# Probabilities times v as 12 products a batch instead of 20, with four splits moved between engines and new orders

## The chip, the cores and the metric

The kernel runs as one program on the 8 NeuronCores of one Trainium2 chip (two dies, cores 0 to 3 and 4 to 7). The metric is the device time in microseconds of the slowest core. Every core runs the whole front of the network on all 64 batches, and only the last part (from the final layer norms on) on its own 8.

## What is computed

```python
def _L0_gnn_ref(h, W, adj):                    # B 64, N 128, D 128, 4 heads of 32
    q, k, v = (qkv[0], qkv[1], qkv[2])         # qkv = h @ W, split by head
    scores = einsum('bhid,bhjd->bhij', q, k) / sqrt(HEAD_DIM) + mask
    attn = softmax(scores, axis=-1)
    out = einsum('bhij,bhjd->bhid', attn, v)
...
x = _layernorm(x + _L0_gnn_ref(x, L0_gnn_W, adj))             # attention
x = _layernorm(x + _L1_gnn_ref(x, L1_gnn_W, adj, L1_gnn_bias))  # three neighbour sums, mixed by W
x = _layernorm(x + _L2_gnn_ref(x, adj, ...))   # sums, 256 hidden channels, two batch norms
x = _layernorm(x + _L3_gnn_ref(x, adj, ...))   # two graph layers, LSTMs over windows of 1 to 4
```

Only the first block, and the work around it that shares its engines, is touched by the change.

## The kernel before

The 64 batches go in 16 groups of 4. For a group, `queries` and `keys` (TensorE) multiply the weights by xt, which is held as a high part `xt_hi` and a remainder `xt_lo` (three products each, line 594), into PSUM banks R0 and R1. Each result is again split into a high part and a remainder, `q_parts` and `k_parts`, and DMAs issued by SyncE (`lay_queries`, `lay_keys`, L516) lay these out as `q_pairs` and `k_head`. `values` (L732) makes v, which is kept in three bf16 parts, `v_first`, `v_second` and `v_third`.

For a batch, `scores` (L692) fills a bank; VectorE adds the mask and takes the row maximum (`masked_max`, L995); ScalarE takes the exponent (`exp`, L830); TensorE transposes it by head (L630); ScalarE writes the high part of the scaled probabilities (`probs_high`, L785) and VectorE the remainder (`probs_low`, L924). `attend` (L642) is the product of the probabilities and v: for each of 4 heads, five products of 34 columns (32 of v, one of ones for the row sum, one spare), the high probabilities with v's three parts and the low with two, all summed in one stretch of bank OB. VectorE takes the reciprocal of the row sums (`attention_scale`, L933) and multiplies (`attention_out`, L942). The next `attend` waits for `attention_out`, since OB is one bank.

The later blocks of older groups run between these: `aggregate` (L594 with adj), `mix` (L621), `neighbours` (L659) and `hidden` (L594 with w1t) on TensorE, with their evacuations (`sums_out` L791, `agg_high` L805, `hidden_out` L812, `x2_apply` L822) on ScalarE, sums and statistics (L912, L918, L962, L983) on VectorE, and the small arithmetic of the layer norms (L1085 to L1144) on GpSimd.

What sets the order is a table for each engine, written out by hand: `FILL_*` for the first groups, `TURN_*` repeated for groups 5 to 13 (a **turn** is one pass of that table: one group's work of each kind), `DRAIN_*` for the last. An engine takes its stages strictly in the order of its table and waits on semaphores in them. The numbers in a table are the batch or group relative to the turn.

In the kernel before, the splits stand like this. k: ScalarE writes the high part (`k_high`, L872) and a full copy (`k_full`, L876), and GpSimd subtracts the two (`k_low`, L1165). xt: ScalarE writes the high part (`xt_high`, L893), GpSimd the remainder (L1197). q: as k (L863, L867, L1160).

`keep_clock` (L95) issues products of 512 columns on an idle operand, whose results nobody reads, where TensorE would stand idle: 16 at the very start (`CLOCK_SETUP`), and so many ahead of the stages named in `CLOCK_GAPS`. SyncE loads the inputs, and in its turn -1 (t.c == -1), just behind the layout of group 0, the first two groups of x, `w_l1`, `w1t`, `bn1p`, `w2t`, `bn2p`, `wg` and `lstm_b` (L576 to L581). The product with v, as it stands:

```python
terms = [(p, v) for p, last in ((probs_hi, 3), (probs_lo, 2)) for v in range(last)]
for h in range(HEADS):
    for k, (p, v) in enumerate(terms):
        mm = pe.matmul(OB[:, h * VW:(h + 1) * VW], p[:, b % 2, h * N:(h + 1) * N],
                       v_parts[:, group % 2, v, vb, h * VW:(h + 1) * VW],
                       start=(k == 0), stop=(k == len(terms) - 1))
```

## Time and profile before

| | us |
|---|---|
| median of 3 runs | 383.65 (383.48 to 384.74) |
| the profiled execution, its own time | 381.99 |
| its span on the slowest core (core 5) | 380.3 |
| spans of the 8 cores | 377.5 to 380.3 |

| engine | busy us, share of the span |
|---|---|
| TensorE products | 360.0 (95%) |
| ScalarE | 315.0 (83%) |
| VectorE | 270.3 (71%) |
| GpSimd | 230.3 (61%) |

A time is that of the slowest core. The profile is of one execution: its own time is 1.7 us over its span and 1.7 us under the median of the runs. A busy time in the profile is the union of the instructions' durations; since an engine starts its next instruction before the last one has ended, what an instruction costs in a row of back-to-back work is the step from its start to the next start, which is less than its duration.

### The profile page before, as it was taken

Reading aid. Unit: us, or ns where it says so; the run is one execution under the profiler, and the core shown is the slowest. Engines: PE = TensorE matmul, PEld = TensorE weight load, DVE = VectorE, ACT = ScalarE, POOL = GpSimd, SP = SyncE. Lnnn points to the kernel's source line nnn. Section 1 sums busy time; section 2 is a strip of 40 time slices with the busy share of each in tenths; the row PEclk is TensorE's granted clock in tenths of the full one; section 3 lists DMA queues with packets and bytes.
Section 4 is the critical chain, followed back from the end, with each engine's and each line's share of the span. In section 5 each row is a group of like instructions: output and inputs, shape, how many; then the busy total and the mean of one; then the engine's idle time right before and its main releaser. Section 6 shows DMA issues by size and latency. Waiting matters only on the chain. (4 is left out here: it accounts for less than half of the span.)

```text
span 380.3 us, 10464 instructions; the slowest of 8 cores (377.5 to 380.3 us)
## 1 busy us (share of the span) xinstructions
PE 360.0 (95%) x3332; PEld 307.6 (81%) x3332; DVE 270.3 (71%) x1343; ACT 315.0 (83%) x788; POOL 230.3 (61%) x348
## 2 busy tenths in 40 slices
PE   8789899999999999999999999999979988999993
PEld 3377689899999999999999999988834436879992
DVE  6456778779788788887887878877655446357765
ACT  2368999999999999999999999895859844577772
POOL 6174799989898988988889898679600004000002
PEclk9969999999999999999999999999999999999999
DMA  3884754562644636536355355100023000000001
GB/s 90 197 212 95 188 144 96 140 141 69 155 104 122 142 86 150 120 99 161 88 137 112 102 126 121 48 2 3 1 88 135 0 0 2 0 3 0 2 1 55
DMA packets 38280, 33.60 MB, mean 88 GB/s; under 512 B 4177, under 2 KB 29650, under 8 KB 38098
## 3 DMA queue, kind: packets, MB, share of 16 engines
q1 hardware_dynamic: 37346, 32.22, 34.0%
q10 hardware_dynamic: 880, 0.72, 0.6%
q8 instruction: 27, 0.44, 0.5%
q14 instruction: 27, 0.22, 0.2%
HBM read 11.43 MB, written 0.52 MB: 31 GB/s over the span
## 5 line engine op out<-in xcount | busy, mean ns | idle before, releaser
L830 ACT ACTIVATE work_a<-work_a 128x128 f32<-128x128 f32 x256 | 83.6, 431 | 1.2 <-DVE work_a L995 1.2
L995 DVE CUSTOM_DVE_ANT_0 work_a<-bank,mask 128x128 f32<-128x128 f32 x256 | 58.8, 286 | 22.5 <-PE bank L630 13.4
L621 PE MATMUL bank<-w_l,work_a 128*128 128x128 f32 x384 | 54.1, 278 | 0.0
L621 PEld LDWEIGHTS bank<-w_l,work_a 128*128 128x128 f32 x384 | 49.1, 191 | 1.3 <-ACT work_a L791 0.4
L924 DVE SCALAR_TENSOR_TENSOR probs_lo<-bank,probs_hi 128x512 f16<-128x512 f32 x64 | 43.0, 672 | 8.2 <-ACT probs_hi L785 8.1
L692 PE MATMUL bank<-k_head,q_pairs 128*128 128x256 f32 x256 | 44.7, 299 | 3.2 <-DMA q_pairs<-q_parts 2.4
L785 ACT ACTIVATE probs_hi<-bank 128x512 f16<-128x512 f32 x64 | 40.0, 626 | 4.3 <-PE bank L630 4.1
L692 PEld LDWEIGHTS bank<-k_head,q_pairs 128*128 128x128 f32 x256 | 36.7, 193 | 5.6 <-DMA q_pairs<-q_parts 2.8
L630 PE MATMUL bank<-ident,work_a 128*128 128x128 f32 x256 | 39.6, 278 | 1.1 <-DVE probs_lo L924 0.6
L642 PEld LDWEIGHTS bank<-v_parts,probs_hi 128*128 128x128 f16 x768 | 37.4, 96 | 2.5 <-issue 0.9
L642 PE MATMUL bank<-v_parts,probs_hi 128*128 128x34 bf16 x768 | 39.1, 178 | 0.3 <-DVE probs_lo L924 0.2
L642 PE MATMUL bank<-v_parts,probs_lo 128*128 128x34 bf16 x512 | 37.1, 177 | 0.0
L1087 POOL TENSOR_TENSOR work_a<-work_a,neg_half_wide 128x4 f32<-128x4 f32 (+1 forms) x34 | 33.2, 977 | 2.7
L630 PEld LDWEIGHTS bank<-ident,work_a 128*128 128x128 f32 x256 | 30.1, 143 | 4.0 <-ACT work_a L830 3.1
L791 ACT COPY work_a<-bank 128x384 f32<-128x384 f32 x64 | 32.5, 508 | 0.8 <-PE bank L594 0.5
L1135 POOL TENSOR_TENSOR x_lo<-work_a,x_hi 128x256 fp32r<-128x256 f32 x32 | 23.1, 735 | 15.1 <-ACT x_hi L799 15.0
L1752 POOL TENSOR_TENSOR ln_ve<-ln_mv,eps_wide 128x4 f32<-128x4 f32 x2 | 0.4, 202 | 51.1 <-DVE ln_mv L1730 51.1
L642 PEld LDWEIGHTS bank<-v_parts,probs_lo 128*128 128x128 f16 x512 | 30.9, 96 | 0.0
L1120 POOL TENSOR_SCALAR work_a<-work_a 128x128 f32<-128x128 f32 x64 | 27.8, 448 | 3.4 <-POOL work_a L1087 2.6
L912 DVE BATCH_NORM_STATS2 work_a<-work_a 128x6 f32<-128x128 f32 x128 | 27.9, 279 | 1.9 <-POOL work_a L1129 1.7
L822 ACT ACTIVATE work_a<-work_a 128x128 f32<-128x128 f32 x64 | 26.9, 517 | 2.7 <-POOL work_a L1107 2.5
L1300 PE MATMUL bank<-work_b,w2t 128*128 128x512 f32 x64 | 27.7, 594 | 1.2 <-ACT work_b L1282 1.2
(184 smaller groups left out, 976.6 us busy)
## 6 DMA issues: line engine op xcount, KB each, us to landing
k_head<-k_parts SPq DMA_DIRECT2D x64, 128.0 KB, 2.6
q_pairs<-q_parts SPq DMA_DIRECT2D x62, 128.0 KB, 2.3
work_a<-in_xt SPq DMA_DIRECT2D x16, 256.0 KB, 3.3
work_a<-in_x SPq DMA_DIRECT2D x16, 256.0 KB, 3.5
k_head<-k_parts SPq DMA_DIRECT2D x60, 64.0 KB, 2.1
lstm_w<-in_lstm_w SPq DMA_DIRECT2D x1, 2048.0 KB, 8.7
out<-fin SPq DMA_DIRECT2D x2, 256.0 KB, 2.0
k_head<-k_parts ACTq DMA_DIRECT2D x4, 64.0 KB, 2.9
```

The lines of the kernel that those rows point to most:

```text
L621: mm = pe.matmul(z_bank(y)[:, b * D:(b + 1) * D], agg3[:, b % 2, k * N:(k + 1) * N], w_l1[:, k, :], start=(k == 0), stop=(k == 2))
L630: mm = pe.transpose(PTB[:, h * N:(h + 1) * N], scores[:, b % 2, h * N:(h + 1) * N], ident[:])
L642: mm = pe.matmul(OB[:, h * VW:(h + 1) * VW], p[:, b % 2, h * N:(h + 1) * N], v_parts[:, group % 2, v, vb, h * VW:(h + 1) * VW], start=(k = ...
L692: mm = pe.matmul((S0, S1)[b % 2][:, 2 * pair * N:2 * (pair + 1) * N], q_pairs[:, par, pair, slot * N:(slot + 1) * N], k_head[:, par, part, ...
L785: act.mul(probs_hi[:, b % 2, :], PTB[:], PROB_SCALE).then_inc(pt_hi, 1)
L791: act.copy(agg3[:, y % 2, :], y_bank(y)[:, 0:3 * N]).then_inc(y_out, 1)
L830: e = act.activation(scores[:, b % 2, cols], scores[:, b % 2, cols], ACT.Exp, bias=neg_max[:, b % 2, h:h + 1], scale=-1.0)
L912: dve.bn_stats(ln_st[:, i, b, :], src[:, b * D:(b + 1) * D]).then_inc(stat_sem, 1)
L924: dve.scalar_tensor_tensor(probs_lo[:, b % 2, :], PTB[:], PROB_SCALE, probs_hi[:, b % 2, :], ALU.mult, ALU.subtract).then_inc(pt_out, 1)
L995: op = dve.tensor_tensor_reduce(scores[:, b % 2, cols], (S0, S1)[b % 2][:, cols], mask[:], -1.0, 3.0e38, ALU.add, ALU.min, neg_max[:, b % ...
L1087: pool.tensor_tensor(ln_rs[:, i, at], ln_rs[:, i, at], neg_half[:, at], ALU.pow).then_inc(done, 1)
L1120: op = pool.tensor_scalar(x1_of(pc)[:, cols], attn[:, pc.par, cols], neg_mean[:, 0, b:b + 1], ln_rs[:, 0, b:b + 1], ALU.add, ALU.mult)
```

## The change

Seven things change together.

1. `attend` makes three products for each head: the high probabilities with v's first two parts side by side (68 columns), the high probabilities with the third part, added to the second half (34 columns), and the low probabilities with the first two parts (68 columns). That is 12 a batch instead of 20, and the same 680 columns. The result stands in two halves for each head.
2. `attention_scale` gets a `tensor_reduce` on VectorE that adds the two halves (256 values in, 128 out, both in bank OB) behind the reciprocal; `attention_out` reads its result.
3. `k_full` on ScalarE is gone; `k_low` moves from GpSimd to VectorE and reads bank R1.
4. `xt_high` moves from ScalarE to GpSimd, just ahead of `xt_low` there.
5. All order tables are new.
6. The loads of x and of the weights that SyncE issued in turn -1 are issued in turn 0 (x, `w1t`, `bn1p`, `w_l1`) and turn 1 (the rest).
7. `CLOCK_SETUP` is 10 instead of 16; `CLOCK_GAPS` gets entries ahead of `attend` 0 (4) and `anorm_t` 0 (5) and loses the one ahead of `aggregate` 62 (5).

```diff
-        CLOCK_SETUP = 16
+        CLOCK_SETUP = 10
...
+        CLOCK_GAPS = {("values", 0): (YB, 14), ("queries", 1): (YB, 4), ("attend", 0): (ZB, 4), ("anorm_t", 0): (ZB, 5),
+                      ("transpose", 3): (YB, 5), ("transpose", 5): (YB, 5)}
...
-                    if t.c == -1:
+                    if t.c == 0:
 
                         for g in range(2):
                             sp.dma_start(xg[:, g, :], io["x"][:, g * T:(g + 1) * T]).then_inc(xg_ld[g], 16)
...
                     for h in range(HEADS):
-                        for k, (p, v) in enumerate(terms):
-                            mm = pe.matmul(OB[:, h * VW:(h + 1) * VW], p[:, b % 2, h * N:(h + 1) * N],
-                                           v_parts[:, group % 2, v, vb, h * VW:(h + 1) * VW],
-                                           start=(k == 0), stop=(k == len(terms) - 1))
+                        head = slice(h * VW, (h + 1) * VW)
+                        both, second = (OB[:, (2 * h + k) * VW:(2 * h + 2) * VW] for k in range(2))
+                        first_parts = v_parts[:, group % 2, 0:2, vb, head]
+                        high, low = (p[:, b % 2, h * N:(h + 1) * N] for p in (probs_hi, probs_lo))
+                        pe.matmul(both, high, first_parts, start=True, stop=False)
+                        pe.matmul(second, high, v_parts[:, group % 2, 2, vb, head], start=False, stop=False,
+                                  skip_group_check=True)
+                        mm = pe.matmul(both, low, first_parts, start=False, stop=True)
                     mm.then_inc(av_mm, 1)
...
-                    elif stage == "k_full":
-                        need(act, k_mm, at + 1)
-                        need(act, k_lo_done, at)
-                        act.copy(k_full, R1[:]).then_inc(k_out, 1)
...
-                        dve.reciprocal(recip, by_head(OB)[:, :, HD]).then_inc(av_recip, 1)
+                        dve.reciprocal(recip, by_head(0)[:, :, HD]).then_inc(av_recip, 1)
+                        dve.tensor_reduce(head_sums,
+                                      OB[:, 0:HEADS * 2 * VW].rearrange("p (h k v) -> p h v k", k=2, v=VW)[:, :, 0:HD, :],
+                                      AX_X, ALU.add).then_inc(av_sum, 1)
```

Of the order tables, three places. On TensorE at the start of the program, ahead of the first scores (L95 is the idle product, L701 `queries` 0, L713 `keys` 0, L731 and L732 `values`), the kernel before has:

```order
L95 MATMUL bank<-idle_operand 128x512 x16
L701 MATMUL bank<-work_a,wqkv 128x512
L713 MATMUL bank<-work_a,wqkv 128x512
L95 MATMUL bank<-idle_operand 128x512 x14
L732 MATMUL bank<-wqkv,work_a 128x128 x4
```

and the changed one:

```order
L95 MATMUL bank<-idle_operand 128x512 x10
L713 MATMUL bank<-work_a,wqkv 128x512
L701 MATMUL bank<-work_a,wqkv 128x512
L95 MATMUL bank<-idle_operand 128x512 x14
L731 MATMUL bank<-wqkv,work_a 128x128 x4
```

Six idle products are gone ahead of the first product of data, and `keys` 0 now stands ahead of `queries` 0.

On SyncE, behind the layout of group 0 (`q_pairs` and `k_head` are that layout, `in_xt` the load of the next group), the kernel before has:

```order
L544 DMA work_a<-in_xt 128x512
L576 DMA work_a<-in_x 128x512 x2
L577 DMA w_l<-in_w_l 128x384
L579 DMA w1t<-in_w1t 128x256
L579 DMA bn1p<-in_bn1p 128x6
L581 DMA w2t<-in_w2t 128x256
L581 DMA bn2p<-in_bn2p 128x3
L581 DMA wg<-in_wg 128x256
L581 DMA lstm_b<-in_lstm_b 128x32
L516 DMA q_pairs<-q_parts 64x512 x2
```

and the changed one:

```order
L539 DMA work_a<-in_xt 128x512
L511 DMA q_pairs<-q_parts 64x512 x2
L511 DMA k_head<-k_parts 32x4x128 x4
L511 DMA q_pairs<-q_parts 64x512 x2
L511 DMA k_head<-k_parts 32x8x128 x4
L539 DMA work_a<-in_xt 128x512
L571 DMA work_a<-in_x 128x512 x2
```

The layout of group 1 comes directly behind the load of xt, and the other loads behind that layout.

On VectorE in a turn, between the maximum of the turn's second batch and its third (L942 and L937 are `attention_out`, L962 and L957 `second_sum`, L1051 `k_low`, L912 in the first and L900 in the second the statistics of x2, L924 and L912 `probs_low`, L933 and L924 the reciprocal), the kernel before has, ahead of that second maximum, from `agg_low` on:

```order
L976 TENSOR_TENSOR agg_lo<-bank,agg_hi 128x512
L962 TENSOR_TENSOR work_a<-bank,work_a 128x512
L933 RECIPROCAL work_a<-bank 128x4
L924 SCALAR_TENSOR_TENSOR probs_lo<-bank,probs_hi 128x512
L942 TENSOR_TENSOR work_a<-bank,work_a 128x128
L912 BN_STATS work_a<-work_a 128x6 x4
```

and the changed one, behind it:

```order
L937 TENSOR_TENSOR work_a<-bank,work_a 128x128
L957 TENSOR_TENSOR work_a<-bank,work_a 128x512
L1051 TENSOR_TENSOR k_parts<-bank,k_parts 128x512
L912 SCALAR_TENSOR_TENSOR probs_lo<-bank,probs_hi 128x512
L900 BN_STATS work_a<-work_a 128x6 x4
L924 RECIPROCAL work_a<-bank 128x4
L925 TENSOR_REDUCE bank<-bank 128x128
```

`k_low` stands ahead of a `probs_low`, and each reciprocal is followed by the sum of the halves, with other work between that sum and the `attention_out` that reads it.

## Rows read from the trace of the kernel before

**Rows 1.** Spans and granted TensorE clock of two cores

```profile
core 2: 377.5 us, clock 0.997
core 5: 380.3 us, clock 0.990
```

**Rows 2.** Core 5: stretch, length, busy PE, PEld, DVE, ACT, POOL, clock, DMA, GB/s

```profile
8.00:19.50 11.50, 8.24 (x37) 3.95 (x35) 4.60 (x11) 3.88 (x7) 2.73 (x5) 1.00 0.72 174
19.50:28.00 8.50, 7.71 (x54) 7.08 (x55) 4.69 (x32) 5.29 (x14) 6.89 (x8) 0.60 0.81 208
118.40:133.70 15.30, 15.30 (x178) 14.73 (x177) 12.61 (x72) 15.30 (x41) 13.30 (x20) 1.00 0.51 125
```

**Rows 3.** Timeline of TensorE in a turn: start us, us, what

```profile
120.14 0.23 PE L642 MATMUL bank<-v_parts,probs_hi 128*128 128x34 bf16 x3
...
120.64 0.72 PE L692 MATMUL bank<-k_head,q_pairs 128*128 128x256 f32 x4
...
121.72 0.39 PE L594 MATMUL bank<-xt_hi,wqk_hi 128*128 128x512 f32 x1
...
137.08 0.39 PE L594 MATMUL bank<-xt_hi,wqk_hi 128*128 128x512 f32 x1
```

**Rows 4.** Timeline of the start, all engines; in brackets idle time and who ended it

```profile
1.37 6.47 PE L95 MATMUL bank<-idle_operand 128*128 128x512 bf16 x16 [1.37 <-POOL idle_operand L225]
...
5.07 0.41 ACT L851 CAST wqk_hi<-wqkv 128x256 fp32r<-128x256 f32 x1 [2.54 <-DMA wqkv<-in_wqkv]
...
7.68 1.02 PE L701 MATMUL bank<-work_a,wqkv 128*128 128x512 f32 x2
...
9.40 3.19 PE L95 MATMUL bank<-idle_operand 128*128 128x512 bf16 x14
...
12.96 1.68 ACTq L516 DMA_DIRECT2D q_pairs<-q_parts  x2
...
13.37 0.29 DVE L1032 TENSOR_REDUCE degs<-anorm 128x1 f32<-128x128 f32 x1
13.57 0.28 DVE L1033 TENSOR_REDUCE degs<-anorm_t 128x1 f32<-128x128 f32 x1
...
19.48 1.21 PE L692 MATMUL bank<-k_head,q_pairs 128*128 128x256 f32 x8 [2.40 <-DMA q_pairs<-q_parts]
```

**Rows 5.** DMA issues of the first 24 us: count, KB each, median us to landing

```profile
q_pairs<-q_parts SPq DMA_DIRECT2D x4, 128.0 KB, 2.6
q_pairs<-q_parts ACTq DMA_DIRECT2D x2, 128.0 KB, 4.7
```

**Rows 6.** Timeline of VectorE in a turn

```profile
120.69 0.68 DVE L962 TENSOR_TENSOR work_a<-bank,work_a 128x512 f32<-128x512 f32 x1
121.28 0.17 DVE L933 RECIPROCAL work_a<-bank 128x4 f32<-128x4 f32 x1
121.38 0.66 DVE L924 SCALAR_TENSOR_TENSOR probs_lo<-bank,probs_hi 128x512 f16<-128x512 f32 x1
121.95 0.28 DVE L942 TENSOR_TENSOR work_a<-bank,work_a 128x128 f32<-128x128 f32 x1
122.15 0.86 DVE L912 BATCH_NORM_STATS2 work_a<-work_a 128x6 f32<-128x128 f32 x4
```

**Rows 7.** Timeline of ScalarE in the same turn

```profile
123.10 0.62 ACT L876 COPY work_a<-bank 128x512 f32<-128x512 f32 x1
123.58 0.65 ACT L785 ACTIVATE probs_hi<-bank 128x512 f16<-128x512 f32 x1
...
126.75 0.68 ACT L893 CAST xt_hi<-work_a 128x512 fp32r<-128x512 f32 x1
127.26 1.70 ACT L822 ACTIVATE work_a<-work_a 128x128 f32<-128x128 f32 x4
```

**Rows 8.** GpSimd, groups over the whole run: count, busy us, mean ns, idle before

```profile
L1165 POOL TENSOR_TENSOR k_parts<-work_a,k_parts 128x512 fp32r<-128x512 f32 x15 | 19.4, 1290 | 5.3 <-ACT work_a L876 4.2 <-ACT k_parts L872 0.4
L1177 POOL COPY xres<-work_a 128x512 f32<-128x512 f32 x2 | 1.2, 610 | 0.0
```

278 lines of the change are left out of this document (133 added, 145 removed), and 41 rows, old and new, of tables (DRAIN_ACT, DRAIN_DVE, DRAIN_POOL, FILL_POOL).

## The prediction, made before the changed kernel ran

> **What bounds the kernel now.** First the spans and the clock of all cores: most cores show a clock of 0.99 and take 2 to 3 us longer than the one core at 0.997 [rows 1]. The busy times by stretch say why: from 19.5 to 28 us core 5 was granted 0.60 on average, elsewhere full speed [rows 2]. Of TensorE's two levels (1.2 and 2.4 GHz) it had the lower for most of that stretch, after it had stood idle ahead of the first scores. Then the stretch of one turn, 118.4 to 133.7 us: TensorE and ScalarE are both busy for 15.30 of 15.30 us, VectorE 12.61, GpSimd 13.30. So two engines are full, and neither waits for the other in any way that the profile shows. The timeline of TensorE gives the length of a turn: the first product of `keys` starts at 121.72 and again at 137.08, 15.36 us [rows 3]. Nine turns (138 us) go like this, and the groups before and behind them, down to about 250 us, nearly so. Behind the attention part lie some 100 us (batch norm, graph layers, LSTM) that the change does not touch.
>
> So the gain is what TensorE gets rid of, provided that each of the other three engines fits into the shorter turn; and, apart from that, what the first 20 us get rid of.
>
> **TensorE, the products with v.** One `attend` takes from 120.14 to 120.64, that is 0.50 us for 20 products, 25 ns each [rows 3]; 34 columns at 2.4 GHz would be 14 ns, so 25 is a floor for one product and not its columns. For the price of 68 columns, the nearest row at full clock is the idle product: 14 of 512 columns in 3.19 us [rows 4]; the last one's duration of about 0.39 us is in that, which leaves 13 steps of 215 ns, 213 for the columns and 2 besides. 68 columns are then 28 + 2 = 30 ns, above the floor. A head becomes 30 + 25 + 30 = 85 ns, four heads 0.34 us. Saved: 0.16 us a batch, 64 x 0.157 = **10.0 us**, all of it on the engine that is full. The bounds of one wide product are 25 ns (only the floor counts: 0.20 us a batch, 12.8 us in all) and 50 ns (as two narrow ones: nothing is saved). A line drawn between the rows of 34 and of 512 columns gives 38 ns, 0.40 us an `attend`, 6 us in all. I take 30, since the row of 512 shows next to no fixed part.
>
> The Trainium skill ("TensorE: Matmul & The Clock Gate", section "Wait — 56ns, not 53.3ns?") has starts no closer than about 25 ns however few the columns, and columns at 2.4 GHz plus 2.5 ns above that. By it a wide product would be 30.8 ns and the gain 9.7 us. The 25 ns of [rows 3] agree with its floor; no row here has 68 columns.
>
> **ScalarE** loses `k_full` (123.10 to the next start at 123.58, 0.48 us) and `xt_high` (126.75 to 127.26, 0.51) [rows 7]: 1.0 us a turn. 15.30 becomes 14.3, against a TensorE turn of 15.36 - 0.63 = 14.73. It stops being a bound, and by itself saves nothing.
>
> **GpSimd** loses `k_low` (1.29 us) and gets `xt_high`, for which its copy of the same 512 columns is the nearest row, 0.61 us [rows 8]: 13.3 becomes about 12.6. The copy stands behind `k_low`'s old place and waits for `keys`; the remainder of xt is needed only in the next turn. At nothing.
>
> **VectorE** gets two things. `k_low` on 512 columns from PSUM costs what `second_sum` costs, 120.69 to 121.28, 0.59 us [rows 6]. The sum of the halves reads 256 values and writes 128. The step of `attention_out` (128 values, PSUM) is 121.95 to 122.15, 0.20 us, that of `second_sum` (512) 0.59, so 256 values are 0.33 us by the line between them. The two reductions of 128 values to one that follow each other step by 0.20 (13.37 to 13.57) [rows 4], as `attention_out` does, so a reduction is no slower by itself. The bounds for this one are 0.20 and 0.60, since it writes 128 results into the bank that it reads from, in pairs 34 words apart, which no row shows. At 0.33: four a turn are 1.32, with `k_low` 1.9 us. 12.61 + 1.9 = 14.5 of 14.73 us. In that 12.61 is the tail of each instruction ahead of an idle stretch; counted in steps from start to start, VectorE's work in a turn is some 12.1 us, so 14.0 after. VectorE fits, with 0.2 to 0.7 us to spare: it is the tightest point of the change.
>
> What waits on VectorE now: the sum of the halves comes before `attention_out`, and the next `attend` waits for that. In the order of after, `attention_scale` and `attention_out` have a maximum or statistics between them, so the engine doesn't idle for its own result, but the path from one `attend` to the next gets longer by 0.33 us and by the work between. Laying a turn's TensorE stages end to end at the steps of before, the shortest way from one `attend` to the next is some 2.3 us, which VectorE must use for a reciprocal, a sum, a maximum (four of 0.21) and the multiplication, 1.5 us. It holds, and so does the way of k to the next scores (`k_low` is done half a turn before it is laid out for them). For waits of a few tenths where the tables are tight I take 0.06 us for each of 16 groups, **1.0 us lost**.
>
> The Trainium skill ("VectorE: DVE Perf Modes", section "Rules for kernel authors") speaks against this edit: it calls `tensor_reduce` the slowest operation of VectorE and advises to restructure where it is on a hot path. The reductions of [rows 4], at the step of an ordinary operation, do not bear that out so far; if it held here twice over, VectorE would become the bound (below).
>
> **The start.** `keys` and `queries` of group 0 begin at 7.68 us, right behind 16 idle products [rows 4], yet ScalarE had its weights at 5.07, and xt was asked for at the same time: the data was there, and TensorE was still warming. Ten products end at 1.37 + 10 x 0.43 = 5.6 us (512 columns at 1.2 GHz are 0.43). The two products of data then start at the lower level and finish at about 8.2 instead of 9.40. Next, the layout of group 0 ended the wait of the first scores: they start at 19.48, released by the move of q [rows 4]. ScalarE issued that move between 12.96 and 14.64, and it took 4.7 us to land where SyncE's own take 2.6 [rows 5]; the loads of xt, x and the weights went out beside it (DMA busy 0.72 in that stretch [rows 2]). In after these come later. Issue 1.2 us earlier, landing some 2 us faster: scores 0 at about 16.3, **3.2 us gained**, and since TensorE is never idle for long behind it, the whole kernel moves with it. Bounds: 1.2 (only the earlier issue; then xt of group 2, still loaded there, was the reason) and 4.5.
>
> **The clock.** Core 2, which kept its clock, is 2.8 us faster than core 5. Whether after keeps it rests on how TensorE's idle stretch ahead of the scores turns out: it is shorter by the 3 us, and two new sets of idle products stand near it, but the shift may put the same idle time elsewhere. The time is that of the slowest of eight cores, so one core that falls is enough. I take it as unchanged.
>
> **The sum** against the profiled execution (span 380.3, own time 381.99): 380.3 - 10.0 + 1.0 - 3.2 = 368.1, and the same 12.2 us off the median of 383.65 gives **371.4 us**. The loss of the five idle products ahead of `aggregate` 62 costs nothing where they filled idle time, and 1.1 us at most either way.
>
> **Rivals.**
> A. As above, but every core keeps its clock: another 2.8 us, 368.6. For it: core 2 did so with the old start.
> B. The tables are too tight: three engines above 95% of a turn pass small waits on. 0.3 us a turn and group more, some 14 of them: 4 us, 375.4. Against it: before, two engines shared a turn at 100% each without visible waits.
> C. The wide product costs as its columns do between the two rows (38 ns), gain 6 instead of 10: 375.4. At 50 ns no gain: 381.4.
> D. The sum of the halves costs 0.60 us. VectorE's steps are 12.1 + 0.6 + 2.4 = 15.1, with its waits of 0.3 a turn of 15.4, today's length: what is left is the start and a little of the last groups, 379.
> E. Slower than before: the sum costs 0.8 us (read and write in one bank taking turns, or pairs fetched one at a time). VectorE's turn is 12.1 + 0.6 + 3.2 + 0.3 = 16.2, 0.85 over today's, on some 14 groups 12 us, less the 3.2 of the start: 392. It decides from 0.64 us on, where 14 x (13.0 + 4 x 0.64 - 15.36) equals the 3.2 of the start. Against it: every row of VectorE reads PSUM at one value per cycle.
>
> **Chances.** The forecast 0.42, A 0.27, B 0.14, C 0.05 (with 0.01 for no gain at all), D 0.07, E 0.05. The range takes in the forecast, A with the lower bounds of its terms, B and C: 366.0 to 377.0; D and E, 0.12, lie outside. Faster by over 0.3% (what a measurement of this kernel can tell from no change, 1.2 us) 0.93, within 0.3% 0.02, slower 0.05.
>
> **What the profile of after would show.** `attend` in 0.34 us from its first start to the next stage's; a turn, from `keys` to `keys`, of 14.8 us, with TensorE still busy throughout, ScalarE about 0.4 us idle and VectorE above 14 us busy; `TENSOR_REDUCE` at a duration of 0.41 us, which is a step of 0.33; the first product of data near 5.6 and the first scores near 16.3 us. A turn above 15 us with VectorE busy throughout and TensorE waiting for L925 or `attention_out` is D or E; waits of TensorE spread over several releasers is B. A clock of 1.00 on all cores in the first 40 us is A. I would be wrong altogether if the reduction costs twice its row, or if the moves of group 0 land late without the loads too.

## The result and the profile after

| | median us | range | span of the profiled run, slowest core |
|---|---|---|---|
| before | 383.56 | 382.67 to 384.74 | 380.3 |
| after | 379.07 | 377.68 to 382.72 | 377.4 |

The ratio is 0.9899, with a 95% interval of 0.9859 to 0.9939. The kernel became faster by 4.5 us, where 12.2 had been forecast, and its time lies 2.1 us above the upper end of the range. Some executions of the kernels, of before too, ran with one die or both at a lower granted clock and 3% or more longer; medians, spans and ratios below leave these out.

Which part of the sum failed is seen when the time is cut at points of TensorE's timeline: the first scores of batches 0, 20 and 56, and the first product with `w2t` of the batch norm. The loop (`TURN_*`) lies between batches 20 and 56, nine turns. Each number is the mean of the 8 cores of the profiled run. The forecast takes its 3.2 us off the start, and its 9.0 us (10.0 less 1.0) off the batches evenly, 0.14 us each.

| us, mean of 8 cores | to scores 0 | scores 0 to 20 | 20 to 56 | 56 to batch norm | rest | sum |
|---|---|---|---|---|---|---|
| before | 18.9 | 67.5 | 138.2 | 58.4 | 95.8 | 378.9 |
| forecast | 15.7 | 64.7 | 133.1 | 57.3 | 95.8 | 366.7 |
| after | 16.0 | 68.9 | 134.7 | 59.2 | 95.8 | 374.5 |

The start came as forecast. The first 20 batches, which should have taken 2.8 us less, take 1.4 us more: 4.2 of the 7.8 us that are missing. The loop misses 1.6 and the last groups 1.9. On top of that, the slowest core of the profiled execution, which sets the time, is 1.4 us above the mean core before (380.3) and 2.9 after (377.4); the forecast has no term for that.

TensorE's idle time (every gap before one of its instructions, mean of the 8 cores) says where it waited: from scores 0 to 20 it is 3.1 us before and 5.7 after, from 20 to 56 it is 0.0 and 1.0, in the last groups 3.9 and 5.3.

**TensorE in a turn.** The timeline of core 6 after, which answers to [rows 3] (start us, us, what):

```profile
116.74 0.48 PE L591 MATMUL bank<-xt_hi,wqk_hi 128*128 128x512 f32 x1
...
119.42 0.20 PE L641 MATMUL bank<-v_parts,probs_hi 128*128 128x68 bf16 x1
119.46 0.18 PE L642 MATMUL bank<-v_parts,probs_hi 128*128 128x34 bf16 x1
119.49 0.19 PE L644 MATMUL bank<-v_parts,probs_lo 128*128 128x68 bf16 x1
119.52 0.19 PE L641 MATMUL bank<-v_parts,probs_hi 128*128 128x68 bf16 x1
...
119.78 0.72 PE L692 MATMUL bank<-k_head,q_pairs 128*128 128x256 f32 x4
...
129.55 1.16 PE L659 MATMUL bank<-ahat_t,work_a 128*128 128x128 f32 x8
130.54 0.20 PE L641 MATMUL bank<-v_parts,probs_hi 128*128 128x68 bf16 x1
...
131.56 0.48 PE L591 MATMUL bank<-xt_hi,wqk_hi 128*128 128x512 f32 x1
132.34 0.64 PE L692 MATMUL bank<-k_head,q_pairs 128*128 128x256 f32 x4
```

An `attend` takes 0.36 us (119.42 to 119.78; 0.345 to 0.359 over the loop), a wide product steps by 30 ns. This turn, from `queries` to `queries`, is 14.82 us. `neighbours`, which took 0.89 us before, now takes 0.99 (129.55 to 130.54): its first product steps by 0.21 us in the place of 0.11.

**Busy times by stretch**, core 6 after (length, then PE, PEld, DVE, ACT, POOL, clock, DMA share, GB/s), as in [rows 2]:

```profile
28.00:38.00 10.00, 8.07 (x80) 6.10 (x80) 7.43 (x48) 7.57 (x21) 6.68 (x9) 1.00 0.98 209
38.00:57.00 19.00, 15.75 (x131) 13.04 (x131) 13.86 (x76) 12.15 (x33) 13.99 (x22) 0.82 0.67 147
118.40:133.70 15.30, 15.30 (x149) 14.58 (x148) 14.69 (x83) 15.01 (x40) 13.19 (x21) 1.00 0.55 136
```

In this stretch of the loop TensorE is full. From 28 to 38 us it is idle for 1.9 of 10 us, with the DMA engines at 0.98, and behind that it was granted 0.82 on average.

**VectorE**, the same core, for [rows 6]:

```profile
120.25 0.17 DVE L924 RECIPROCAL work_a<-bank 128x4 f32<-128x4 f32 x1
120.33 0.40 DVE L925 TENSOR_REDUCE bank<-bank 128x128 f32<-128x256 f32 x1
120.65 0.28 DVE L990 CUSTOM_DVE_ANT_0 work_a<-bank,mask 128x128 f32<-128x128 f32 x1
...
122.52 0.68 DVE L1051 TENSOR_TENSOR k_parts<-bank,k_parts 128x512 fp32r<-128x512 f32 x1
123.11 0.68 DVE L912 SCALAR_TENSOR_TENSOR probs_lo<-bank,probs_hi 128x512 f16<-128x512 f32 x1
```

The sum of the halves steps by 0.32 us (duration 0.40), `k_low` by 0.59, both as costed.

**The start**, core 6 after, all engines, for [rows 4]:

```profile
1.37 4.13 PE L95 MATMUL bank<-idle_operand 128*128 128x512 bf16 x10 [1.37 <-POOL idle_operand L224]
...
5.86 1.13 PE L713 MATMUL bank<-work_a,wqkv 128*128 128x512 f32 x2 [0.35 <-DMA wqkv<-in_wqkv]
...
16.18 1.19 PE L692 MATMUL bank<-k_head,q_pairs 128*128 128x256 f32 x8 [1.26 <-DMA k_head<-k_parts]
```

**The fill**, core 6 after: SyncE's queue, GpSimd and TensorE, three timelines.

```profile
26.85 0.43 SPq L573 DMA_DIRECT2D w1t<-in_w1t  x1
27.33 0.43 SPq L573 DMA_DIRECT2D bn1p<-in_bn1p  x1
27.80 0.43 SPq L574 DMA_DIRECT2D w_l<-in_w_l  x1
28.35 1.16 SPq L511 DMA_DIRECT2D q_pairs<-q_parts  x2
```

```profile
30.70 0.61 POOL L1190 CAST xt_hi<-work_a 128x512 fp32r<-128x512 f32 x1 [0.51 <-DMA work_a<-in_xt]
34.05 0.51 POOL L1178 CAST adj_hi<-adj_split_t 128x384 fp32r<-128x384 f32 x1 [2.73 <-DMA bn1p<-in_bn1p]
...
37.84 1.27 POOL L1193 TENSOR_TENSOR xt_lo<-work_a,xt_hi 128x512 fp32r<-128x512 f32 x1
```

```profile
39.21 0.76 PE L591 MATMUL bank<-xt_hi,wqk_hi 128*128 128x512 f32 x1 [2.22 <-issue]
...
41.95 1.19 PE L692 MATMUL bank<-k_head,q_pairs 128*128 128x256 f32 x4 [1.11 <-issue]
```

The late loads left SyncE at 26 to 28 us. `bn1p`, 3 KB, landed 6.7 us after its issue. GpSimd's `late_split` waited 2.73 us for it; `xt_low` of group 3 stands behind `late_split` in GpSimd's table, and `keys` of group 3 needs it: TensorE was idle for 2.22 us. The layout of group 2 went out behind the same loads (its twelve DMAs were issued from 28.35 to 36.1 us), its last piece landed at 41.86, and the scores of batch 8 waited for that. In the loop the last piece lands some 2 us behind its issue, here 5.7. The clock fell at 39.2 us for 6.8 us on this core, and around there on six of eight.

**The loop's second wait.** SyncE's queue in a turn of after, core 6:

```profile
136.20 1.16 SPq L511 DMA_DIRECT2D q_pairs<-q_parts  x2
137.40 2.60 SPq L511 DMA_DIRECT2D k_head<-k_parts  x4
140.05 1.24 SPq L511 DMA_DIRECT2D q_pairs<-q_parts  x2
141.33 2.64 SPq L511 DMA_DIRECT2D k_head<-k_parts  x4
```

and in a turn of before, core 5 (its first scores started at 118.56):

```profile
119.72 1.14 SPq L516 DMA_DIRECT2D q_pairs<-q_parts  x2
123.26 3.21 SPq L516 DMA_DIRECT2D k_head<-k_parts  x4
126.52 1.21 SPq L516 DMA_DIRECT2D q_pairs<-q_parts  x2
127.77 2.92 SPq L516 DMA_DIRECT2D k_head<-k_parts  x4
```

Before, the layout of the next group began 1.2 us behind the first scores of a group; after, 3.9 us behind them (132.34 to 136.20), since ScalarE's table now has `q_full`, `probs_high`, `sums_out` and `exp` ahead of `q_high`. The twelve issues take 7.6 us of SyncE's time in the rows of after and 8.5 in those of before, where SyncE also stood waiting between them; the landing of one takes 2.5 us and more. If a group's first scores start within 0.12 us of its last landing, I count them as having waited for it. In the loop (groups 5 to 13, 8 cores, 72 cases) that was so 0 times before and **26 times after**. One of them, core 0 after, whose last piece landed at 176.53:

```profile
175.47 0.40 PE L591 MATMUL bank<-xt_lo,wqk_hi 128*128 128x512 f32 x1
176.62 0.71 PE L692 MATMUL bank<-k_head,q_pairs 128*128 128x256 f32 x4 [0.76 <-issue]
```

The idle time ahead of these 26 is the 1.0 us that TensorE stood idle in the loop.

### The profile page after: what moved, and what is told of

It is laid out like the page before. It is cut to its first block and busy times, and to the rows that moved or that the text cites. A ratio compares the mean times of both kernels' runs of the same rounds, so it can differ in the third digit from the quotient of the medians.

```text
span 377.4 us, 9488 instructions; the slowest of 8 cores (369.8 to 377.4 us)
## 1 busy us (share of the span) xinstructions
PE 350.4 (93%) x2812; PEld 295.6 (78%) x2818; DVE 295.7 (78%) x1422; ACT 301.9 (80%) x758; POOL 218.4 (58%) x348
## 5 line engine op out<-in xcount | busy, mean ns | idle before, releaser
L829 ACT ACTIVATE work_a<-work_a 128x128 f32<-128x128 f32 x256 | 81.8, 403 | 1.7 <-DVE work_a L990 1.7
L784 ACT ACTIVATE probs_hi<-bank 128x512 f16<-128x512 f32 x64 | 38.5, 602 | 8.9 <-PE bank L627 8.8
L912 DVE SCALAR_TENSOR_TENSOR probs_lo<-bank,probs_hi 128x512 f16<-128x512 f32 x64 | 43.6, 682 | 1.1 <-ACT probs_hi L784 1.0
L692 PEld LDWEIGHTS bank<-k_head,q_pairs 128*128 128x128 f32 x256 | 36.1, 192 | 8.4 <-issue 6.0
L790 ACT COPY work_a<-bank 128x384 f32<-128x384 f32 x64 | 30.6, 478 | 5.4 <-PE bank L591 4.6
L641 PE MATMUL bank<-v_parts,probs_hi 128*128 128x68 bf16 x256 | 29.6, 194 | 1.4 <-DVE probs_lo L912 0.8
L900 DVE BATCH_NORM_STATS2 work_a<-work_a 128x6 f32<-128x128 f32 x128 | 27.9, 280 | 3.7 <-POOL work_a L1124 2.7
L1115 POOL TENSOR_SCALAR work_a<-work_a 128x128 f32<-128x128 f32 x64 | 27.8, 448 | 3.5 <-POOL work_a L1082 2.8
L644 PE MATMUL bank<-v_parts,probs_lo 128*128 128x68 bf16 x256 | 29.1, 192 | 0.0
L642 PE MATMUL bank<-v_parts,probs_hi 128*128 128x34 bf16 x256 | 28.6, 180 | 0.0
L1278 ACT ACTIVATE work_b<-wide,bn_fin 128x512 f32<-128x512 f32 x32 | 23.5, 803 | 5.5 <-DVE bn_fin L1228 4.0
L641 PEld LDWEIGHTS bank<-v_parts,probs_hi 128*128 128x128 f16 x256 | 23.3, 97 | 4.5 <-issue 2.3
```

The source lines that it names most:

```text
L641: pe.matmul(both, high, first_parts, start=True, stop=False)
L642: pe.matmul(second, high, v_parts[:, group % 2, 2, vb, head], start=False, stop=False, skip_group_check=True)
L644: mm = pe.matmul(both, low, first_parts, start=False, stop=True)
L692: mm = pe.matmul((S0, S1)[b % 2][:, 2 * pair * N:2 * (pair + 1) * N], q_pairs[:, par, pair, slot * N:(slot + 1) * N], k_head[:, par, part, ...
L784: act.mul(probs_hi[:, b % 2, :], PTB[:], PROB_SCALE).then_inc(pt_hi, 1)
L790: act.copy(agg3[:, y % 2, :], y_bank(y)[:, 0:3 * N]).then_inc(y_out, 1)
```

## The experiments

Five causes were put against each other. **Q**: in the fill the late loads hold up GpSimd and the layout, by their place in SyncE's queue. **T**: the late loads' traffic makes the layout of groups 1 and 2 land late, whatever the order. **L**: the way of q and k to the next scores is too late in the loop. **K**: the falls of the clock. **V**: VectorE with its 14.69 of 15.30 us.

### Parts of the change: products, VectorE

Before, with the products and the sum alone:

```diff
+pe.matmul(both, high, first_parts, start=True, stop=False)
+pe.matmul(second, high, v_parts[:, group % 2, 2, vb, head], start=False, stop=False, skip_group_check=True)
+mm = pe.matmul(both, low, first_parts, start=False, stop=True)
...
+dve.tensor_reduce(head_sums, ..., AX_X, ALU.add).then_inc(av_sum, 1)
```

> The kernel before with one part of the change alone: probabilities times v as 12 products a batch in the place of 20, and VectorE's sum of the halves; all orders, ScalarE's steps, k_low on GpSimd, the loads and the start stay as before. The prediction said that ScalarE, busy 15.30 of 15.35 us a turn, would be next to set the turn, and that ScalarE's 1.0 us a turn makes room for the products' gain. By it the turn stays 15.2 to 15.35 and the time 381 to 383 (before: 382.7 to 383.6). The rival (TensorE alone sets the turn, ScalarE's queue has slack) expects the turn at 14.8 to 14.95 in orders that were made for the old lengths, and 375 to 378. A third: VectorE's sum in an order without room for it makes the turn longer, over 384.

Measured: 383.47 us, ratio 1.0026 (1.0012 to 1.0040), 0.5 us over the first theory's range. The turn stayed at 15.33 to 15.35 us on all cores, as it expected. Busy times of core 3, the same columns as above:

```profile
118.40:133.70 15.30, 14.98 (x145) 14.22 (x145) 13.76 (x76) 15.30 (x41) 13.32 (x20) 1.00 0.53 119
```

TensorE has idle time (14.98), ScalarE has none. This bears out the reading of two full engines: without ScalarE's 1.0 us a turn the products gain nothing. The run also keeps all of before's tables, and none takes ScalarE's two steps off alone, so the new orders' share in making room is not separated.

After, with the products undone (20 narrow ones, no sum):

> After's kernel with one part undone: probabilities times v as 20 narrow products a batch again, without VectorE's sum; after's orders, loads, start, k_low on VectorE and xt_high on GpSimd all stay. The prediction's term for the products is 10.0 us for 64 batches (0.156 us a batch, 0.62 us a turn). TensorE was the bound in after, so the turn is to be 15.5 to 15.65 us (after 14.87 to 15.12) and the time 387 to 389.5. The rival (the wide products' gain is partly waiting at other engines already) expects less to be lost: turn 15.2 to 15.4, 382 to 385.

Measured: 383.01 us, ratio 1.0007 (0.9975 to 1.0039). The turn is 15.34 to 15.45 us (means over seven turns of each core), `neighbours` 0.89 again.

```profile
118.40:133.70 15.30, 15.30 (x181) 14.63 (x178) 13.18 (x73) 14.62 (x39) 12.64 (x20) 1.00 0.50 123
```

The products are worth about 4 to 5 us in after's tables, not 10: the rival holds, the time inside its 382 to 385 and the turn at its upper end. The stretches say why (mean of cores, against after): scores 0 to 20 +1.0, 20 to 56 +3.8, last groups +0.4. In the fill and at the end TensorE waits for other things, and shorter products mostly lengthen its waits there: its idle time from scores 0 to 20 is 4.1 us with the narrow products and 5.7 with the wide ones.

After without the sum of the halves; v's second part times the high probabilities, its third part and the low probabilities times the second part are left out of the result:

```diff
-dve.tensor_reduce(head_sums, ..., AX_X, ALU.add).then_inc(av_sum, 1)
...
-need(dve, av_sum, b + 1)
...
-    head_sums, recip...
+    by_head(0)[:, :, 0:HD], recip...
```

> The changed kernel without the sum of the halves: attention_out reads the first half alone, so v's second part times the high probabilities, the third part and the low probabilities times the second part are left out of the result; TensorE computes them as before. Theory P (TensorE is full and sets the turn, VectorE fits): a turn stays 14.9 us, 0 to 1 us gained in all. Theory V (VectorE with its 14.2 us is what made the turn 14.9 instead of 14.73, through waits): a turn of 14.7 us and 3 to 4 us gained, 375.

Measured: 376.79 us, ratio 0.9856 (0.9804 to 0.9908), which overlaps that of after. The turns are 14.85 to 15.02 us as in after, with VectorE a good 1 us less busy (core 6):

```profile
118.40:133.70 15.30, 15.30 (x150) 14.59 (x148) 13.60 (x77) 15.01 (x40) 13.11 (x21) 1.00 0.54 123
```

V falls: VectorE does not set the turn. The median is 2.3 us below after's, though, between the two theories (0 to 1 and 3 to 4 us). On the mean core the profiled execution gains 1.5 us from scores 0 to 20 and 0.5 in the loop. One kernel's executions differ by 0.9 us in the first 20 batches (e5 and e15 below), so whether the sum costs something in the fill stays open.

### The fill: loads and GpSimd's queue

All late loads back to their old place:

```diff
-                    if t.c == 0:
+                    if t.c == -1:
...
-                    if t.c == 1:
+                    if t.c == -1:
```

> The changed kernel with all loads of x and the weights issued again behind the layout of group 0, everything else as changed. Theory Q (queue): in the changed kernel GpSimd's late_split waits until 34 us for the late bn1p, xt_low 3 stands behind it, keys 3 starts only at 39.2 us and the clock of most cores falls at about 40 us. Then this run has keys 3 at some 33 us at the latest and no fall at 40, but the first scores come at about 18.5 instead of 16.2 us and may cost a fall near 20: about 376 us against 379 for the changed one. Theory T (traffic): the late loads lengthen the moves of group 1 and 2 (6 us to landing near 36 us); the same run then gains 3 us too, but the two runs beside it gain nothing. Theory V (VectorE is the bound): no change, 379.

Measured: 378.75 us, ratio 0.9906 (0.9875 to 0.9937), as after, where Q and T both expected 376. Scores 0 still start at 15.6 to 16.5 us, so the start's gain does not come from the later loads. No core loses its clock at 40 us, but six do at 28 to 31. What the fill gains at 40 us it loses at 28, where the layout of group 1 now stands behind all the loads (scores 4 at 28.1 to 29.6 us, in after 25.7 to 27.8); `keys` of group 3 starts at 39.1 to 41.0 us, not by 33.

Only `w1t` and `bn1p` early:

```diff
+                    if t.c == -1:
+                        for tile, name in ((w1t, "w1t"), (bn1p, "bn1p")):
+                            sp.dma_start(tile[:], io[name]).then_inc(mlp1_loaded, 16)
                     if t.c == 0:
...
-                        for tile, name in ((w1t, "w1t"), (bn1p, "bn1p")):
-                            sp.dma_start(tile[:], io[name]).then_inc(mlp1_loaded, 16)
```

> The changed kernel with only w1t and bn1p (131 KB) issued behind the layout of group 0; x, w_l1 and the rest stay late. Theory Q: GpSimd never waits for bn1p, keys 3 starts by 35 us, scores 8 at about 36.5 instead of 38.4 to 41.9 us, no fall of the clock at 40 us: 374 to 375 us. Theory T: the moves of group 2 still take 5 to 6 us to land and ScalarE still waits some 3 us for them, so at most 1 us is gained: 378. Theory V: 379.

Measured: 375.78 us, ratio 0.9829 (0.9797 to 0.9860), 3.3 us below after. GpSimd on core 2:

```profile
31.45 0.51 POOL L1179 CAST adj_hi<-adj_split_t 128x384 fp32r<-128x384 f32 x1
...
36.03 1.27 POOL L1194 TENSOR_TENSOR xt_lo<-work_a,xt_hi 128x512 fp32r<-128x512 f32 x1
```

`late_split` no longer waits, `keys` of group 3 starts at 36.0 to 37.6 us on all cores (after: 36.3 to 39.9), one core of eight loses its clock at 39 us instead of six, and scores 0 to 20 take 66.8 us instead of 68.9. The gain is far over the 1 us that T allows, and 0.8 us short of Q's 374 to 375. On four cores the layout of group 2 still lands 3.5 us and more behind its last issue, and the scores of batch 8 wait for it there.

After with GpSimd's table turned round:

```diff
 FILL_POOL = (..., ("xt_high", 3),
-    ("late_split", 0), ("first_sum", 0), ("xt_low", 3), ...
+    ("xt_low", 3), ("late_split", 0), ("first_sum", 0), ...
```

> The changed kernel with one move in GpSimd's order: xt_low 3 stands ahead of late_split and first_sum 0, the loads stay late. Theory Q: what it costs to wait for bn1p is then only late_split's own delay, and keys 3 starts by 34 us: 374 to 376 us. Theory T: as with w1t early, at most 1 us, 378. Both theories: nothing changes from group 5 on, a turn stays 14.9 us.

Measured: 378.13 us, ratio 0.9880 (0.9854 to 0.9906). `keys` of group 3 starts at 36.4 to 37.5, but then the scores of batch 8 wait for the layout of group 2 until 39.1 to 42.2 (e2: 36.8 to 39.8). Q's 374 to 376 missed; the time is T's 378. So Q's wait of GpSimd is real, but it alone is worth little: the same loads hold up two things, and taking one wait away shows the other. Whether the layout of group 2 lands late by its place behind the loads or by their traffic, no run separates; its issues start only 0.6 us later in after (27.9 on core 0) than in e2 (27.3).

### The loop: q_high first

```diff
 TURN_ACT = (
-    ("q_full", 1), ("probs_high", -1), ("sums_out", -9), ("exp", 0), ("q_high", 1), ("x1_high_0", -2),
+    ("q_high", 1), ("q_full", 1), ("probs_high", -1), ("sums_out", -9), ("exp", 0), ("x1_high_0", -2),
```

> After's kernel with one step moved: ScalarE's q_high of the next group stands first in its turn, ahead of q_full, as it stood in the kernel before (there second). Theory L (layout path): in the loop of after the four to twelve DMAs that lay queries and keys out begin 3.9 us behind the previous group's first scores (before: 1.1 us), and in about half of the groups the next first scores start 0.09 us behind the last landing, that is, TensorE waits for them. With q_high first the first four issues begin some 2.5 us earlier, the landing no longer ends the wait, and the turn is 14.85 us on every core instead of 14.87 to 15.12: scores 24 to 52 take 0 to 2 us less, the kernel 376.5 to 378.5 (after: 379.1). The rival (the turn's uneven length comes from TensorE's own queue and the clock, not from the landing) expects turns as in after and 379.1. A second rival: q_high first delays probs_high of the batch before, on which attend waits, and the turn grows by up to 0.3 us, 381 to 383.

Measured: 375.53 us, ratio 0.9821 (0.9796 to 0.9845). SyncE's queue on core 0, where the first scores of the group before started at 128.15:

```profile
129.40 1.15 SPq L511 DMA_DIRECT2D q_pairs<-q_parts  x2
132.64 2.60 SPq L511 DMA_DIRECT2D k_head<-k_parts  x4
135.29 1.24 SPq L511 DMA_DIRECT2D q_pairs<-q_parts  x2
136.57 2.65 SPq L511 DMA_DIRECT2D k_head<-k_parts  x4
```

The layout begins 1.25 us behind the scores again, the turn is 14.83 to 14.89 us on seven cores (15.05 on one), and scores waited for their landing 8 times of 72. The first issue comes 2.7 us earlier than in after, but SyncE then waits ahead of `k_head`, and the last issue ends only 1.1 us earlier (11.1 us behind the scores in place of 12.2, medians over the loop). That is enough to take the landing off TensorE's path. But the loop's gain is 1.3 us (134.7 to 133.4), and the rest, 2.0 us, showed in the first 20 batches, which the edit does not touch. Both edits together:

> The two edits that give back the late waits, together: the loads of w1t and bn1p at once behind the first layout (as in e2_w1t_early), and q_high first in ScalarE's turn (as in e5_q_high_first). If the two waits stand one behind the other on TensorE's path, the gains add: e2 was 3.3 us below after, e5 is expected 0.6 to 2.6 us below it, so 373 to 375.2. If e5 brings nothing, 375.8 as e2.

Measured: 374.21 us, ratio 0.9778 (0.9761 to 0.9795), **the lowest median of all kernels here** that have more than one time. The same kernel took 375.36 us on another chip (e16).

These runs were on different chips, so the shares were measured again, after beside each of the three edits on one chip.

> After's kernel, unchanged, on the chip of the three runs beside it. In its first runs (another chip) the mean span of its eight cores was 373.7 to 375.7, and the profile showed the first 20 batches 2.0 us slower than that of e5_q_high_first, whose edit does not touch them. If that was the chip, after shows here 66.9 to 67.5 us from scores 0 to scores 20 and about 377.5; if it belongs to the kernel, 68.9 and 379.

> e5_q_high_first again (q_high first in ScalarE's turn), beside after. Its edit acts from scores 24 on: the loop (scores 20 to 56) 1.3 us shorter than after's on the mean of the cores, the first 20 batches the same. By theory L (the layout path) 1.0 to 1.6 us below e14_after_again; the rival, that all 3.5 us of e5 come from the edit, expects 3 us and more.

> e2_w1t_early again (w1t and bn1p loaded early), beside after. By theory Q (late_split waits for bn1p, keys of group 3 behind it) the first 20 batches are 1.5 to 2.5 us shorter than e14_after_again's on the mean of the cores and the loop is the same: 2 to 3.3 us below after. If after's late keys 3 were a matter of its chip, under 1 us.

> e6_loads_and_q_high again (w1t and bn1p loaded early, and q_high first), beside after. If the queue of the fill and the layout path of the loop are two separate causes, it is below after by the sum of what e15 and e17 bring, 3.5 to 5 us; if they share a cause, by no more than the larger of the two.

| us | median | mean core span, mean of the runs | scores 0 to 20 | 20 to 56 | waits for the landing, of 72 |
|---|---|---|---|---|---|
| after (e14) | 378.47 | 373.6 | 68.5 | 134.8 | 21 |
| q_high first (e15) | 376.36 | 372.1 | 67.8 | 133.3 | 3 |
| w1t, bn1p early (e17) | 376.32 | 372.3 | 66.9 | 134.2 | 15 |
| both (e16) | 375.36 | 371.0 | 66.8 | 133.1 | 0 |

The two are separate and add up on the mean core: 1.5 and 1.3 us alone, 2.6 together. L is worth 1.5 us where the loop says it is, and TensorE's idle time in the loop agrees (1.3 us in e14, 0.2 in e15, 0.1 in e16). The early loads are worth 1.6 us in the fill.

After's first 20 batches are slow here too, so that belongs to the kernel; the 2.0 us that e5 seemed to gain there were mostly its executions and its chip (0.7 here). In the medians, which are the slowest core's, the two edits add up less: 3.1 us together, 2.1 each alone. With both, the loop is at the forecast's 133.1 us. The first 20 batches are not: 66.8 us against 64.7, with TensorE idle for 4.3 us (3.1 before). The nine new idle products ahead of `attend` 0 and `anorm_t` 0 lie in that stretch too, 1.9 us at 0.215 each; no run takes them out, and what they cost stays open.

### The clock

After with 8 idle products ahead of `keys` of group 3 and 4 ahead of scores 8:

```diff
-CLOCK_GAPS = {..., ("transpose", 5): (YB, 5)}
+CLOCK_GAPS = {..., ("transpose", 5): (YB, 5), ("keys", 3): (YB, 8), ("scores", 8): (YB, 4)}
```

> After's kernel with 12 idle products more, 8 ahead of keys of group 3 and 4 ahead of the scores of batch 8, where TensorE stood idle for 2.2 and 1.1 us at 37 to 42 us; nothing is loaded earlier. Theory K (the clock's fall at 40 us is a term of its own): six of eight cores fell to the lower level there for 3.4 to 6.8 us, each 3.4 us at half clock costs about 1.7 us of work, so without the fall the slowest core gains 1.5 to 3 us: 376 to 377.6, and no core shows a lower granted clock at 38 to 46 us. The rival (the idle time there is a wait for data and the clock's fall lies inside it) expects the same time as after, 379.1 within 0.5, even where the clock stays up.

Measured: 377.55 us, ratio 0.9865 (0.9852 to 0.9878). No core falls at 40 us any more. The slowest core:

```profile
core 7: 376.1 us, clock 0.996
```

It kept a clock of 0.996 and took 376.1 us. The median is 0.9 us below e14's and 1.5 below after's first, inside K's range. But the mean core shows no clear gain: 373.9 us over the runs, in after 374.5 at first and 373.6 in e14. So the price of these falls is 1.5 us at most and not clear of the spread between chips. The idle products cost something too: from `keys` of group 3 to scores 8 it takes 1.6 to 2.3 us, where four of e2's cores need 0.8.

The best version (e6) with idle products, first at both places, then only ahead of scores 0:

```diff
-CLOCK_GAPS = {..., ("transpose", 5): (YB, 5)}
+CLOCK_GAPS = {..., ("transpose", 5): (YB, 5), ("scores", 0): (YB, 8), ("keys", 3): (YB, 2), ("scores", 8): (YB, 4)}
...
+CLOCK_GAPS = {..., ("transpose", 5): (YB, 5), ("scores", 0): (YB, 8)}
```

> The version of e6_loads_and_q_high (w1t and bn1p loaded early, q_high first in ScalarE's turn) with 14 idle products more: 8 ahead of the scores of batch 0, where TensorE stands idle for 1.9 to 2.0 us at 14.5 to 16.5 us and six of eight cores then fall to the lower level for 3.4 us, 2 ahead of keys of group 3 and 4 ahead of the scores of batch 8. Theory: with the idle time filled no core falls, each core that fell gains 1 to 2 us, and as the slowest core is one that fell, the time goes from 374.2 to 372.3 to 373.3. The rival (what a fall costs lies in waits for data, as e7's cores that no longer fell at 40 us hardly showed a faster slowest core) expects 374.2 within 0.5. A third: idle products ahead of scores 0 run at the lower level and hold the scores back, over 375.

> The version of e6_loads_and_q_high with only the 8 idle products ahead of the scores of batch 0, and none of e10's six at 37 to 40 us. In e10 the scores of batch 8 came 2.1 us behind the first product of keys 3 on its undisturbed cores, in e6 1.2 us, so the pads there cost about 1 us of work on every core, while scores 0 and 4 were no later than in e6. Theory: the six pads are what made e10 slower than e6, the eight at 15 us are free; no core falls at 16 us, and the time is 373.2 to 374.2 (e6: 374.2, e10: 375.95). The rival (a fall taken away at 16 us is worth 1.5 us to each core, as much as 3.4 us at half clock) expects 372.5 to 373. A third: the eight cost something too, 374.5 to 375.5.

Measured: e10 375.96 us, ratio 0.9833 (0.9781 to 0.9886); e9 375.65 us, 0.9814 (0.9779 to 0.9850). Neither is faster than e6 (374.21; 375.36 as e16), although the fall at 16 us is gone on every core. One of e9's:

```profile
core 2: 371.1 us, clock 0.999
```

A clock of 0.999 and 371.1 us: e6 has cores at 0.992 with 370.6. One reading is that what the clock is worth there is hidden behind landings that TensorE waits for anyway; no run shows it by itself. In e10, one core instead fell at 54.5 us for 6.8 us and was the slowest, 376.5 us. My expectation for e9 (373.2 to 374.2) missed; its third branch (374.5 to 375.5) was nearest. Its 375.65 us is 1.4 above e6 but 0.3 above e16, the same kernel as e6 on another chip, so no difference is shown either way.

Before with the shorter start alone:

```diff
-CLOCK_SETUP = 16
+CLOCK_SETUP = 10
```

> The kernel before with one number changed: 10 idle products at the start in the place of 16, the rest as before. The prediction put 2.0 of the start's 3.2 us on the six idle products that fall away ahead of the first product with data (7.68 against 5.6 us) and said that what the start gains moves through the whole kernel. By it the first scores start 2 us earlier, and the kernel takes 380.5 to 381.8 (before: 382.7). The rival (in the fill other things end the waits: loads, the layout, the clock) expects the gain to be used up by 45 us: 382.7 within 0.6. A third: with the products earlier, a longer fall of the clock in the fill, up to 384.

Measured: 381.79 us, ratio 0.9979 (0.9966 to 0.9992): 0.9 us for a start that is 2 us earlier, inside the 380.5 to 381.8 that the prediction's term gives. Its cores:

```profile
core 2: 374.0 us, clock 0.999
...
core 6: 380.2 us, clock 0.984
```

Core 2 had no fall and is 3.5 us faster than core 2 before [rows 1]: there the start's gain did move through the whole kernel. On cores 0, 4 and 6 the lower level lasted 10.2 us in the place of 6.8, and the slowest core decides.

### What is left

The loads of `w2t`, `bn2p`, `wg` and `lstm_b` two turns later, on top of e6:

```diff
-                    if t.c == 1:
+                    if t.c == 3:
```

> The version of e6_loads_and_q_high with the loads of w2t, bn2p, wg and lstm_b two turns later, ahead of the layout of group 5 in the place of group 3, where SyncE has nothing to issue for 7 us (64 to 71). In e6 the slowest core (3) issued them at 37 to 41.5 us, one of them for 2.5 us, its layout of group 3 followed at 41.6 directly behind and landed at 52.2, and scores 12 started 0.09 us later, 13.7 us behind scores 8; on core 1 that took 12.5. Theory Q (SyncE's queue, again): scores 12 follow scores 8 by 12.4 to 12.6 us on every core, the slowest core is 0.7 to 1.2 us faster, 373.0 to 373.6 (e6: 374.2). The rival (the layout's landing is late by the DMA load of that stretch, x and xt of later groups included, not by the order of issue): 374.2 within 0.5.

Measured: 374.05 us, a single time, as e6. In the profile scores 12 follow scores 8 by 12.4 to 13.0 us on seven cores and by 13.8 on one (e6: 12.4 to 12.7 on five, 13.7 to 14.0 on three; the same kernel as e16: one at 13.9). A small effect is neither shown nor excluded; this stays open.

The last group's `queries`, `keys` and their splits earlier, on top of e6:

```diff
 DRAIN_PE = (
-    ("scores", 56), ("aggregate", 47), ("transpose", 55), ("scores", 57), ("queries", 15), ("attend", 54),
-    ("keys", 15), ("mix", 47), ...
+    ("scores", 56), ("queries", 15), ("aggregate", 47), ("transpose", 55), ("keys", 15), ("scores", 57),
+    ("attend", 54), ("mix", 47), ...
 DRAIN_ACT = (
-    ("sums_out", 47), ("probs_high", 55), ("exp", 56), ("q_high", 15), ("x1_high_0", 12), ("k_high", 15),
-    ("q_full", 15), ...
+    ("q_high", 15), ("sums_out", 47), ("probs_high", 55), ("exp", 56), ("k_high", 15), ("q_full", 15),
+    ("x1_high_0", 12), ...
```

> The version of e6 and e16 (w1t and bn1p early, q_high first in the turn) with the last group's queries and keys earlier as well: right behind scores 56 and transpose 55 on TensorE, with q_high and k_high following on ScalarE. In e16 scores 56 to the first product with w2t took 59.0 us on the mean of the cores (before: 58.45, forecast 57.3), and the scores of batch 60 started 0.09 us behind the last landing of group 15's layout on every core, after TensorE had stood idle for 1.2 us. Theory L (layout path) expects those 1.2 us back in part: 58.0 to 58.5, the kernel 0.5 to 1.0 below e6, 373.2 to 374.2. The rival (attend behind it waits for probs_low just the same, 1.0 us at 233 us): the idle time moves to there, 59.0 again and 374.2 to 375.4.

Measured: 375.53 us, ratio 0.9806 (0.9782 to 0.9831). The first scores of groups 14 and 15 waited for their landing in 0 of 16 cases before, in all 16 after and in e16, and here in 8. But the last groups take 59.8 us, not 58.0 to 58.5: the idle time moves on, as the rival has it, and is 0.8 us more than its 59.0. On core 1 TensorE now waits 0.6 us for `probs_low` ahead of a transpose at 223.9 us, and still 0.8 us ahead of an `attend` at 238.2.

From before to after, TensorE's idle time in the last groups grew by 1.4 us on the mean core. The new waits are 0.9 us ahead of scores, 1.1 of `neighbours` for ScalarE's `x2_apply` and 0.6 more of `attend` for `probs_low` (0.8 in place of 0.2); 1.2 us of other waits are gone. What would take the new ones away is not settled.

## Why the prediction was wrong, and where it was right

**What held, by its own steps.**
- What bounds the kernel: TensorE and ScalarE both (e8: without ScalarE's relief and the new tables the products bring nothing; e12: with them and without the products the turn stays at 15.35).
- The products: 0.34 us an `attend`, measured 0.345 to 0.359, a wide product at 30 ns. Rival C (38 ns) did not occur. The Trainium skill ("TensorE: Matmul & The Clock Gate", section "Wait — 56ns, not 53.3ns?") would have it at 30.8 ns; the trace agrees.
- VectorE: the sum 0.32 us a step (0.33 costed), `k_low` 0.59, the turn's 14.5 us came as 14.69 in a stretch of 15.30, which is 14.2 in a turn of 14.82; it does not set the turn (e4), so D and E fall. The Trainium skill's advice against `tensor_reduce` ("VectorE: DVE Perf Modes", section "Rules for kernel authors") is not borne out by this row: 256 values in 0.32 us, on the line of the other operations.
- GpSimd's `xt_high`, 0.61 us, at nothing in the loop.
- The start: first data near 5.6, scores 0 near 16.3 (measured 15.3 to 16.8). But the reason was half wrong: e1 has the old loads and the same start, so it came from the ten idle products (first data at 5.6 in e11 too) and from the new order of group 0's steps, with which scores 0 start at 16.0 in e1 and without which at 17.6 in e11 (means of the cores). The two halves of the 3.2 us came out otherwise too. The first products of data did not take until 8.2 at the lower level: on core 6 the idle products behind them start at 7.68 (9.40 on core 5 before), and ScalarE issues the move of q at 10.76 instead of 12.96. That is 2.2 us for the earlier issue, where 1.2 was costed, and about 1 us for the faster landing in the place of 2.

**Wrong.**
1. *"64 x 0.157 = 10.0 us, all of it on the engine that is full."* It is full in the loop, 36 of 64 batches. There the step held (15.35 to 14.83 us in e5: 0.62 for the products less 0.10 for `neighbours`), 5.1 us of 138.2 with both edits (e16). In the first 20 and the last 8 batches, to which 3.9 of the 9.0 us had been booked, other waits end last; e12 finds 1.4 us there, so 2.5 us of the miss is this step, the largest single share.
2. *"Since TensorE is never idle for long behind it, the whole kernel moves with it"*, and the attribution of the start to the later loads. I took the loads out of the first 19 us and did not follow them to where they went: the steps that wait for them, and the layout behind them on SyncE's queue. That is 1.6 us of the mean core and 2.1 to 3.3 of the slowest (e17, e2), by GpSimd's wait (Q) and the late layout of group 2 together. Rows for it stood ready: [rows 2] shows the DMA at 0.72 to 0.81 in the fill, [rows 5] an issue that lands after 4.7 us instead of 2.6.
3. *"It holds, and so does the way of k to the next scores."* I looked at `k_low`, the step that the change moved to another engine, and not at `q_high`, which the new table puts behind four other stages and which the first of SyncE's twelve issues waits for. That was L, 1.5 us. The 1.0 us of friction was meant for VectorE; it was near the right size in the wrong place, and on top came the 0.10 us a turn of `neighbours`.
4. *"I take the clock as unchanged."* Before, six cores fell once, for 6.8 us, near 20 us (a seventh for 3.4); after, four fell for 3.4 us near 16 and six for 3.4 to 6.8 near 40. e7 prices the second at 1.5 us at most, and on the mean core at nothing clear. The 2.8 us between cores 2 and 5 were not the clock's price alone: cores 4 and 6 before had the same fall of 6.8 us as core 5 and took 378.3 and 378.4 us, 0.8 and 0.9 over core 2. Rival A (a clock kept on all cores, another 2.8 us) did not happen, and where it was brought about (e9) it brought nothing.

Together: of the 7.7 us, the early loads and `q_high` make up 3.1 on the one chip where all four kernels ran (378.47 to 375.36) and 4.9 by the first runs. Rival D gave the very time, 379, by luck: its mechanism, the sum at 0.60 us, did not occur; B, waits spread over the tables, was nearest in kind, but the waits sit at one queue, in some groups, and are larger in the fill than in the turns. With both, the mean core of e16 is 4.1 us over the forecast's 366.7: 2.1 in the first 20 batches, 1.7 in the last groups, 0.4 at the start. Part of that is the products' gain that these stretches do not pay out; the rest, and the 2 us that still separate the slowest from the mean core, stay open.

## What to carry to other kernels

A saving per repetition counts only in the stretches where that engine is the last to be waited for; cut the span into stretches first and multiply within each. When a table of orders changes, walk the queue that nobody counts as busy: for each transfer that must land before the next group, take the step that starts it, its place in the new table, so many issues times their price (here 12 in 7.6 us) and the landing, and compare the sum with the turn. A load that is moved out of one crowded stretch has to be followed into the next one, together with everything that stands behind it in its queue and behind its consumer.

## What was not expected of the hardware

- The first of eight `neighbours` products steps by 213 ns in after and in e4, 112 ns in before and in e12, with the same place in TensorE's table in after and e12. In e8, wide products in before's table, it is 112 too, so it takes both the wide products and the new place. It costs 0.10 us a turn; the cause is open.
- Filling the idle time at 15 us with idle products took the fall there away, but no time off the kernel showed (e9: cores at 0.999 take 370.7 to 372.6 us, e6's at 0.991 to 0.996 369.6 to 373.3). Issuing the first data products 2 us earlier made the stretch at the lower level longer, 10.2 us instead of 6.8 (e11).
- A load of 3 KB took 6.7 us to land when it was issued behind larger ones with the DMA engines at 0.98. Its size did not decide; whether its place behind the others or the full engines did is not separated.
